# The first chunk's convolution on TensorE as products with diagonals of its taps, copies moved to ScalarE, and new orders on four engines

## The chip, the cores and the metric

The kernel runs on the 8 cores of one Trainium2 chip. Each core takes 2 of the 16 batch rows and runs the same program; the cores exchange nothing. The metric is the device time of the slowest core in microseconds (us).

The engines are TensorE (PE), VectorE (DVE), ScalarE (ACT), GpSimd (POOL) and SyncE (SP, which issues all transfers here). Each works through its own instruction queue in order and waits for the others through semaphores.

## The reference, cut to what matters

```python
# token part: K[b, h, t] for 192 rows (the tokens) and 512 columns, from x = C
dt = exp(log_dt); A = -exp(inv_A_real) + 1j * A_imag
C = (B * C) * (exp(dt * A) - 1) / A
V = exp(dtA[:, :, None] * arange(512))
h = 2 * einsum('chn,hnl->chl', C, V).real
# attention part on the normalised h
qk, vg = x @ qk_w.T, x @ vg_w.T            # q, k: 256 columns each; v, g_out: 512 each
q, k, v = (silu(causal_dwconv(a, w)) for a, w in ...)   # depthwise, 4 taps along time
beta = sigmoid(x @ b_w.T + ...) * 2
g = -exp(A_log) * softplus(x @ a_w.T + dt_bias)
# gated delta rule, per head, over time
S = S * exp(g_t); mem = k_t @ S; delta = (v_t - mem) * b_t
S = S + outer(k_t, delta); o_t = q_t @ S
o = rmsnorm(o) * silu(g_out); h = h + o @ o_w.T
# feed-forward part on the normalised h, weights stored as 4-bit codes with scales
gate, up = h @ dequant(gate_up).T          # 2 x 1408 columns
h = h + rmsnorm((silu(gate) * up) @ dequant(down).T)
```

The depthwise convolution is the part that the change touches: every column of q, k and v is replaced by a sum of four earlier values of itself, each times a tap of that column.

## The kernel before

The 192 tokens of a batch row are cut into three chunks of 64, so that a chunk has 128 rows (2 batch rows of 64). Everything is float32. Each chunk c goes through the same pieces, which are functions in the code:

- `widths`, `inverse`, `turns`, `grown`, `weighted` (the head of the token part; index 0 serves chunk 0, index 1 the two others), then per chunk `angles`, `params` and eight `build` parts on VectorE, which fill a table, with `trig` and `powers` on ScalarE; `tokens` on TensorE multiplies it, `evac` on ScalarE copies the result out, `rows_` on VectorE turns it into rows, and `stats` with GpSimd's `root` gives the layer norm.
- `centred`, `normalise`, `columns`: normalised rows, turned into columns `xT`. `project(c, 0)` and `project(c, 1)` give q and k, and v, into two PSUM banks; `logits` and `rates_`, `gates`, `widen` and `spread` give the decays and betas.
- `taken(c, half)` on ScalarE copies a projection from PSUM to `cb`, which holds 3 old columns ahead of the new 64, and multiplies it by the first tap into `cv`. `conv(c, half)` on VectorE adds the other three taps, 4 tiles each, 12 instructions (L850), and copies the last 3 columns to the front of `cb` for the next chunk (L855). `keys` and `values` apply Silu.
- `norms`, `betas`, `expand`, `masked`, `products`, `relate`, `invert`, `factors` prepare blocks of 16 tokens. Then come four steps of the recurrence: `recur(c, s)` on TensorE and ScalarE, `solve(c, s)` (L973, L975) and `carry(c, s)` (L984) on VectorE.
- `squares`, `output`, `attend` end the attention part; `lifted`, `second`, `hidden(c, 0..5)`, `down_first`, `down` are the feed-forward part.

The feed-forward weights are decoded once, in nine pieces. SyncE loads the codes of piece q into one of two buffers as soon as piece q-2 is completely scaled (`load_codes`). `unpack(q)` on VectorE turns the codes into 8-bit floats (L821 to L823); they are multiplied by their scales in part by `scale(q, first, last)` on VectorE (L830) and in part by `codes` on GpSimd (L1077). Pieces 0 and 1 are scaled by GpSimd alone, four instructions each.

The order of the pieces on each engine is written out by hand in `dve_order`, `act_order`, `pe_order` and `pool_order`; no scheduler moves anything. `before_act` and `before_pe` count the pieces ahead of a piece, from which the waits for shared PSUM banks follow.

## Time and profile before

| | us |
|---|---|
| median of 3 runs | 346.81 |
| lowest and highest | 345.7, 348.03 |
| the profiled execution | 344.51 |
| its span on the slowest core (core 7) | 342.7 |
| spans of the eight cores | 337.0 to 342.7 |
| VectorE busy | 237.9 (69%) |
| TensorE busy | 209.9 (61%) |
| ScalarE busy | 103.2 (30%) |
| GpSimd busy | 42.7 (12%) |

The profile shows one execution. Its span runs from the first to the last instruction of the core; the 1.8 us to the execution's own time lie around it. Positions such as "at 98.86 us" count from the start of the span. PEclk is the TensorE clock that the chip granted, as a share of 2.4 GHz. TensorE runs a float32 product in the trace as two records, so 16 products of the program are 32 records.

### The profile page before, as it was taken

How to read it: one execution, taken by the hardware profiler on the slowest of the kernel's cores; microseconds unless marked ns; L12 is line 12 of the kernel's file. 1: busy time of each engine (PE TensorE's matmuls, PEld its weight loads, DVE VectorE, ACT ScalarE, POOL GpSimd, SP SyncE). 2: the span in 40 equal slices, each digit the busy share in tenths (PEclk: the TensorE clock that was granted, in tenths of full speed). 3: DMA queues.
4: the chain of work that ended last, by engine and by line, in shares of the span. 5: the costliest groups of instructions: out<-in, count | busy, mean ns of one | idle time of the engine just before them, and what ended most of it. 6: DMA issues, size and time to landing. Idle time of an engine off the chain costs nothing.

```text
span 342.7 us, 8743 instructions; the slowest of 8 cores (337.0 to 342.7 us)
## 1 busy us (share of the span) xinstructions
PE 209.9 (61%) x3684; PEld 171.2 (50%) x3684; DVE 237.9 (69%) x616; ACT 103.2 (30%) x228; POOL 42.7 (12%) x65
## 2 busy tenths in 40 slices
PE   0000205829036472896995665989999467989991
PEld 0000204819025331785995652468889355459940
DVE  4989999998987497599999978964759713110201
ACT  4240202478210304157403221154680403041100
POOL 2700052050000004812101000101000000010000
PEclk9999999967655567696997565999999755899997
DMA  7992000000000001240120110000100000000101
GB/s 173 279 230 79 2 0 0 1 1 4 0 2 5 4 0 31 59 85 2 48 50 3 50 50 2 1 2 2 31 2 2 2 5 4 0 2 0 34 0 31
DMA packets 6968, 10.91 MB, mean 32 GB/s; under 512 B 2192, under 2 KB 3472, under 8 KB 6928
## 3 DMA queue, kind: packets, MB, share of 16 engines
q1 hardware_dynamic: 6928, 10.35, 12.5%
q8 instruction: 29, 0.48, 0.6%
q14 instruction: 11, 0.09, 0.1%
HBM read 9.55 MB, written 0.79 MB: 30 GB/s over the span
## 4 chain that ended last, share of the span: by engine, by line
DVE 50%; PE 26%; issue 12%; ACT 5%; DMA 2%; SPq 1%; POOL 1%; DVEq 0%; POOLq 0%; ACTq 0%
PE ps L1361 12%; DVE tab L786 4%; DVE scr L784 3%; DVE scr L934 3%; DVE cv L850 3%; DVE ps L783 3%; PE ps L1451 2%; PE ps L1505 2%; PE ps L1456 2%; PE ps L1467 2%; DVE wgu L830 2%; PE ps L1466 1%; DVE arena L937 1%; DVE scr L937 1%; PE ps L1446 1%
## 5 line engine op out<-in xcount | busy, mean ns | idle before, releaser
L1361 PE MATMUL ps<-x2T,wgu 128*128 128x128 f32 x528 | 64.9, 285 | 1.5 <-ACT cb L1203 0.8
L1361 PEld LDWEIGHTS ps<-x2T,wgu 128*128 128x128 f32 x528 | 63.3, 201 | 2.2 <-ACT cb L1203 1.0
L1373 PE MATMUL ps<-tab 128*32 128x32 f32 x384 | 5.2, 213 | 42.0 <-DVE tab L786 42.0
L1361 PE MATMUL ps<-xT,wqkv 128*128 128x128 f32 x192 | 26.3, 305 | 1.5 <-ACT xT L1185 1.5
L1361 PEld LDWEIGHTS ps<-xT,wqkv 128*128 128x128 f32 x192 | 25.6, 219 | 2.3 <-ACT xT L1185 2.3
L1373 PEld LDWEIGHTS ps<-tab 128*32 128x32 f32 x384 | 4.6, 125 | 43.2 <-issue 37.4
L1017 DVE TENSOR_TENSOR hid<-sg,ps 128x256 f32<-128x256 f32 (+1 forms) x18 | 7.0, 396 | 25.3 <-ACT sg L1319 25.1
L1087 POOL TENSOR_SCALAR stat<-stat 128x1 f32<-128x1 f32 x6 | 1.3, 222 | 162.7 <-DVE stat L841 162.6
L850 DVE SCALAR_TENSOR_TENSOR cv<-cb,consts,cv 128x128 f32<-128x128 f32 x72 | 20.6, 346 | 1.3 <-ACT cv L1206 0.9
L1361 PE MATMUL ps<-wo,arena 128*128 128x512 f32 x24 | 16.0, 828 | 8.6 <-DVE arena L1003 8.6
L1109 ACT ACT_TABLE_LOAD x16 | 20.5, 1283 | 1.0 <-PEq L1524 0.7
L1077 POOL TENSOR_TENSOR wgu<-code,scales 128x704 f32<-128x704 fp8e4 x10 | 16.7, 1688 | 25.8 <-DVE code L823 25.8
L1451 PE MATMUL ps<-arena 32*32 32x32 f32 x256 | 5.6, 234 | 22.5 <-DVE arena L973 21.3
L1505 PE MATMUL ps<-wdn,hid 128*128 128x512 f32 x36 | 18.4, 666 | 0.0
L1356 PE MATMUL ps<-consts,xn 128*128 128x128 f32 x24 | 5.2, 356 | 20.2 <-ACT xn L1176 16.4
L1288 ACT ACTIVATE arena<-ps 128x128 f32<-128x128 f32 x12 | 3.3, 278 | 47.1 <-PE ps L1451 47.1
L1451 PEld LDWEIGHTS ps<-arena 32*32 32x32 f32 x256 | 4.2, 142 | 23.8 <-DVE arena L973 22.3
L1169 ACT ACTIVATE ex<-ps,consts 128x256 f32<-128x256 f32 x12 | 7.0, 678 | 28.3 <-PE ps L1373 28.3
L1319 ACT ACTIVATE sg<-ps 128x256 f32<-128x256 f32 (+1 forms) x18 | 6.3, 365 | 27.7 <-PE ps L1361 27.7
L1361 PEld LDWEIGHTS ps<-wo,arena 128*128 128x128 f32 x24 | 6.2, 271 | 16.8 <-DVE arena L1003 8.9
L1356 PEld LDWEIGHTS ps<-consts,xn 128*128 128x128 f32 x24 | 3.5, 178 | 22.2 <-ACT xn L1176 16.9
L1513 PE MATMUL ps<-wdn,hid 128*128 128x512 f32 x30 | 13.4, 592 | 0.0
(210 smaller groups left out, 472.5 us busy)
## 6 DMA issues: line engine op xcount, KB each, us to landing
wqkv<-in_wqkv SPq DMA_DIRECT2D x1, 2048.0 KB, 13.9
code<-in_gup SPq DMA_DIRECT2D x8, 176.0 KB, 5.9
code<-in_dnp SPq DMA_DIRECT2D x5, 256.0 KB, 3.2
wg<-in_wg SPq DMA_DIRECT2D x1, 1024.0 KB, 19.2
wo<-in_wo SPq DMA_DIRECT2D x1, 1024.0 KB, 11.4
out<-htok SPq DMA_DIRECT2D x24, 32.0 KB, 1.7
scales<-in_gus SPq DMA_DIRECT2D x32, 22.0 KB, 5.6
wdn<-in_x SPq DMA_DIRECT2D x1, 384.0 KB, 6.0
```

The source lines that it names most:

```text
L783: go(dve.tensor_tensor(m1, e[:, :, :, lo:lo + m], a, ALU.mult))
L784: go(dve.tensor_tensor(m2, e[:, :, :, lo - m:lo], b, ALU.mult))
L786: return dve.tensor_tensor(e[:, :, :, lo + m:lo + 2 * m], m1, m2, ALU.subtract)
L850: i = dve.scalar_tensor_tensor(rows(cv[:, m, :]), cb[:, m, :, q:q + TC], taps[:, m, q:q + 1], rows(cv[:, m, :]), ALU.mult, ALU.add)
L934: go(dve.tensor_tensor(pr[:, g], lhs[:, g].unsqueeze(2).to_broadcast(full), rhs[:, g].rearrange("p k j -> p j k").unsqueeze(1).to_broadcas ...
L1077: pool.tensor_tensor(tile, value, scales[:, q % 2, 0:tile.shape[-1]], ALU.mult).then_inc(pool_decoded, 1)
L1109: act.preload_act_table_set(name)
L1361: i = pe.matmul(dst, left(k), right(k), start=(k == 0), stop=(k == n - 1))
L1373: i = pe.matmul(ps[32 * s:32 * s + 32, 0, col:col + NB], e[:, 2:4].rearrange("p r e -> p (r e)"), e[:, 0:2].rearrange("p r e -> p (r e)"), ...
L1451: i = pe.matmul(ps[part, 7, P + DV * u:P + DV * u + DV], tri[c][part, NS * u + s, :], resid[part, u, :], start=True, stop=True)
L1505: pe.matmul(ps[:, 6, :], hid[:, k, :], wdn[:, k, :], start=(k == 0), stop=False)
L1513: i = pe.matmul(ps[:, 6, :], hid[:, k, :], wdn[:, k, :], start=False, stop=(k == KF - 1))
```

## The change

The convolution of chunk 0 (`MIXED = 1`) goes from VectorE to TensorE. `diagonals(0)` on ScalarE writes 32 matrices, the identity scaled by one tap column each, into the part of `wgu` that pieces 2 and 3 of the decoded weights fill later; therefore `scale` and `codes` of these pieces wait for the convolution. `mixed(0, half)` on TensorE multiplies them with four shifted views of `cb` and sums in the PSUM bank that the projection had left. `keys(0)` and `values(0)` read that bank. Chunks 1 and 2 keep the convolution on VectorE. The copy of old columns goes from `conv` to `taken` on ScalarE. In `relate` VectorE writes the masked query product once into `dn`, and the new `related` on ScalarE makes its two masked copies.

All four orders are new. Among the moves: on VectorE `widths(1)` comes before `weighted(0)`, the unpacks and scales of pieces 0 to 6 come much earlier, the builds of chunk 1 stand in the recurrence of chunk 0, and `rows_(1)` comes before `attend(0)`; on TensorE `logits(0)` leads the projections, `hidden(0, 4)` and `hidden(0, 5)` come after the recurrence of chunk 1 and `down(0)` after `normalise(2)`.

```diff
+MIXED = 1
@@ orders, VectorE, a few lines
-            conv(0, 0)
             logits(0)
-            unpack(0)
+            grown(1)
             rates_(0)
-            conv(0, 1)
+            unpack(2)
@@ conv on VectorE
-                            dve.wait_ge(b_tap, NM * c + m + 1)
+                            dve.wait_ge(b_tap, NM * (c - MIXED) + m + 1)
...
-                dve.tensor_copy(cb[:, first_:first_ + 4, :, 0:HIST], cb[:, first_:first_ + 4, :, TC:TC + HIST]).then_inc(kept, 1)
@@ scale on VectorE (and alike codes on GpSimd)
+                if q in (2, 3):
+                    dve.wait_ge(b_conv, 1)
+                    dve.wait_ge(b_vconv, 1)
@@ relate on VectorE
-                for h in range(2):
-                    dve.scalar_tensor_tensor(pb[c][:, :, SUB * h:SUB * h + SUB], kk[:, 1], pair[:, h:h + 1], dn, ALU.mult, ALU.mult).then_inc(k_free, 1)
+                dve.tensor_tensor(dn, kk[:, 1], dn, ALU.mult).then_inc(k_free, 1)
@@ ScalarE
+            def diagonals(c):
+                act.wait_ge(const_in, 16 * N_CONST)
+                act.wait_ge(a_set, 2 * c)
+                for m in range(NM):
+                    for q in range(TAPS):
+                        i = act.activation(diagonal[c][:, m, q], ident, ACT.Copy, scale=taps[:, m, q:q + 1])
+                i.then_inc(b_diag, 1)
             def taken(c, half):
...
+                if c:
+                    kept = (b_hist, b_vhist)[half]
+                    act.activation(cb[:, ms_, :, 0:HIST], cb[:, ms_, :, TC:TC + HIST], ACT.Copy).then_inc(kept, 1)
+                    act.wait_ge(kept, c)
...
-                for m in range(4 * half, 4 * half + 4):
+                for m in range(4 * half, 4 * half + 4) if c >= MIXED else ():
...
+            def related(c):
+                act.wait_ge(k_free, c + 1)
...
+                for h in range(2):
+                    act.activation(pb[c][:, :, SUB * h:SUB * h + SUB], dn, ACT.Copy, scale=pair[:, h:h + 1]).then_inc(k_pb, 1)
@@ TensorE
+            def mixed(c, half):
+                pe.wait_ge(b_diag, c + 1)
+                pe.wait_ge(b_cb, 2 * c + half + 1)
+                for m in range(4):
+                    i = product(rows(ps[:, 5 - half, m * P:(m + 1) * P]), lambda q: diagonal[c][:, 4 * half + m, q], lambda q: cb[:, 4 * half + m, :, q:q + TC])
+                i.then_inc((b_conv, b_vconv)[half], 1)
```

Three places in the orders follow, each before and after. An instruction's line number is that of its own kernel.

TensorE in chunk 0, from `normalise(0)` to the first step of the recurrence. `xT,wqkv` are the projections, `wab` the logits, `arena,consts 128x512` the norms, the three groups of 2 `spread` and `betas`, `32x32 x64` the products, `wg` `opened`. Before:

```order
L1356 MATMUL ps<-consts,xn 128x128 x4
L1361 MATMUL ps<-xT,wqkv 128x128 x16
L1361 MATMUL ps<-wab,xT 128x32 x4
L1361 MATMUL ps<-xT,wqkv 128x128 x16
L1407 MATMUL ps<-arena,consts 128x512
L1415 MATMUL ps<-consts,arena 128x128 x2
L1418 MATMUL ps<-consts,arena 128x128 x2
L1426 MATMUL ps<-consts,arena 128x128 x2
L1361 MATMUL ps<-xT,wg 128x128 x16
L1437 MATMUL ps<-arena 32x32 x64
L1446 MATMUL ps<-arena 32x32 x16
```

After:

```order
L1392 MATMUL ps<-consts,xn 128x128 x4
L1397 MATMUL ps<-wab,xT 128x32 x4
L1397 MATMUL ps<-xT,wqkv 128x128 x32
L1397 MATMUL ps<-cb,wgu 128x128 x16
L1459 MATMUL ps<-consts,arena 128x128 x2
L1462 MATMUL ps<-consts,arena 128x128 x2
L1451 MATMUL ps<-arena,consts 128x512
L1470 MATMUL ps<-consts,arena 128x128 x2
L1481 MATMUL ps<-arena 32x32 x64
L1397 MATMUL ps<-cb,wgu 128x128 x16
L1397 MATMUL ps<-xT,wg 128x128 x16
L1490 MATMUL ps<-arena 32x32 x16
```

The two rows `cb,wgu` are `mixed(0, 0)` and `mixed(0, 1)`; the second and `opened(0)` now stand between the products and the recurrence.

VectorE in chunk 1, from `stats(1, 0)` to the convolution. `code0` and `code1` are the two buffers of codes. Before:

```order
L840 BN_STATS stat<-htok 128x6
L841 BN_AGGR stat<-stat 128x2
L821 TENSOR_SCALAR code0<-code0,shift 128x704
L822 TENSOR_SCALAR scr<-code0 128x704
L823 SCALAR_TENSOR_TENSOR code0<-code0,scr 128x704
L830 TENSOR_TENSOR wgu<-code0,scales 128x704 x3
L850 SCALAR_TENSOR_TENSOR cv<-cb,consts,cv 128x128 x12
```

After, from the last scale of piece 3 on:

```order
L841 TENSOR_TENSOR wgu<-code1,scales 128x704
L829 TENSOR_SCALAR code0<-code0 128x512
L830 TENSOR_SCALAR scr<-code0 128x512
L831 SCALAR_TENSOR_TENSOR code0<-code0,scr 128x512
L841 TENSOR_TENSOR wdn<-code0,scales 128x512 x3
L830 TENSOR_SCALAR scr<-code1 128x512
L831 SCALAR_TENSOR_TENSOR code1<-code1,scr 128x512
L841 TENSOR_TENSOR wdn<-code1,scales 128x512 x2
L709 TENSOR_TENSOR angle<-u1,consts 128x704
```

Piece 2 stood here before; now the end of piece 3, pieces 4, 5 and 6 and `angles(2)` stand between the statistics and the two convolutions.

TensorE from `attend(1)` (`wo,arena`) to the projections of chunk 2. The two groups `wdn,hid` are `down_first(0)` and `down(0)`, `x2T,wgu` is `hidden`. Before:

```order
L1361 MATMUL ps<-wo,arena 128x512 x4
L1505 MATMUL ps<-wdn,hid 128x512 x6
L1513 MATMUL ps<-wdn,hid 128x512 x5
L1356 MATMUL ps<-consts,xn 128x128 x4
L1373 MATMUL ps<-tab 32x32 x64
L1361 MATMUL ps<-x2T,wgu 128x128 x32
L1356 MATMUL ps<-consts,xn 128x128 x4
L1361 MATMUL ps<-wab,xT 128x32 x4
L1361 MATMUL ps<-xT,wqkv 128x128 x32
```

After:

```order
L1397 MATMUL ps<-x2T,wgu 128x128 x24
L1397 MATMUL ps<-wo,arena 128x512 x4
L1409 MATMUL ps<-tab 32x32 x32
L1549 MATMUL ps<-wdn,hid 128x512 x6
L1392 MATMUL ps<-consts,xn 128x128 x4
L1409 MATMUL ps<-tab 32x32 x32
L1397 MATMUL ps<-x2T,wgu 128x128 x32
L1392 MATMUL ps<-consts,xn 128x128 x4
L1557 MATMUL ps<-wdn,hid 128x512 x5
L1397 MATMUL ps<-wab,xT 128x32 x4
L1397 MATMUL ps<-xT,wqkv 128x128 x32
```

`down(0)` moved from behind `down_first(0)` to behind `normalise(2)`, half of `tokens(2)` moved ahead, and `hidden(0, 4)` and `hidden(0, 5)` now stand just ahead of `attend(1)`.

## Rows read from the trace of the kernel before

**Rows 1.** The page: busy time of each engine, and VectorE in 40 slices.

```profile
PE 209.9 (61%) x3684; PEld 171.2 (50%) x3684; DVE 237.9 (69%) x616; ACT 103.2 (30%) x228; POOL 42.7 (12%) x65
...
DVE  4989999998987497599999978964759713110201
```

**Rows 2.** Stages: length, busy PE, PEld, DVE, ACT, POOL (instructions), PEclk, DMA share, GB/s.

```profile
99.00:117.00 18.00, 11.57 (x608) 9.87 (x608) 11.98 (x27) 2.39 (x5) 0.00 (x0) 0.50 0.02 4
...
131.00:141.00 10.00, 3.38 (x13) 2.58 (x14) 4.30 (x5) 3.75 (x6) 7.50 (x10) 0.60 0.29 57
```

**Rows 3.** Timeline, SyncE's issues and the VectorE instruction that waited for codes.

```profile
133.93 0.47 SPq L603 DMA_DIRECT2D code<-in_gup  x1
...
163.86 3.66 SPq L610 DMA_DIRECT2D scales<-in_dns  x8
...
140.90 1.01 DVE L821 TENSOR_SCALAR code<-code,shift 128x704 int32<-128x704 int32 x1 [5.21 <-DMA scales<-in_gus]
```

**Rows 4.** Timeline, GpSimd's codes beside `rates_(0)`, and `rates_(2)`.

```profile
70.55 4.48 POOL L1077 TENSOR_TENSOR wgu<-code,scales 128x704 f32<-128x704 fp8e4 x3 [16.57 <-DVE code L823]
...
70.97 1.12 DVE L872 TENSOR_SCALAR arena<-arena 128x16 f32<-128x16 f32 x1 [0.51 <-ACT arena L1249]
...
72.37 1.21 DVE L875 TENSOR_TENSOR arena<-arena,decay_rate 128x16 f32<-128x16 f32 x1
73.62 1.44 DVE L876 TENSOR_SCALAR arena<-arena 128x16 f32<-128x16 f32 x1
...
239.59 0.17 DVE L872 TENSOR_SCALAR arena<-arena 128x16 f32<-128x16 f32 x1 [0.64 <-ACT arena L1249]
```

**Rows 5.** Timeline of VectorE: `conv(0, 0)` and `unpack(0)`.

```profile
64.19 3.48 DVE L850 SCALAR_TENSOR_TENSOR cv<-cb,consts,cv 128x128 f32<-128x128 f32 x12
...
68.39 0.58 DVE L821 TENSOR_SCALAR code<-code,shift 128x704 int32<-128x704 int32 x1
...
69.57 0.89 DVE L823 SCALAR_TENSOR_TENSOR code<-code,scr 128x704 int32<-128x704 int32 x1
```

**Rows 6.** Groups of ScalarE by form: the scaled copies of `taken`.

```profile
L1206 ACT ACTIVATE cv<-cb,consts 128x128 f32<-128x128 f32 x24 | 7.7, 391 | 0.2
```

**Rows 7.** Timeline of TensorE: `project(0, 1)`, `attend(1)`, `down(0)`, `logits(2)`.

```profile
63.42 3.82 PE L1361 MATMUL ps<-xT,wqkv 128*128 128x128 f32 x32
...
209.71 6.30 PE L1361 MATMUL ps<-wo,arena 128*128 128x512 f32 x8 [4.26 <-DVE arena L1003]
...
220.99 4.45 PE L1513 MATMUL ps<-wdn,hid 128*128 128x512 f32 x10
...
237.15 1.08 PE L1361 MATMUL ps<-wab,xT 128*128 128x32 f32 x8 [0.75 <-ACT xT L1185]
```

**Rows 8.** Timeline of VectorE: first solve and carry, end of `output(0)`, two builds.

```profile
98.86 0.29 DVE L973 TENSOR_TENSOR arena<-ps,arena 128x128 f32<-128x128 f32 x1 [0.20 <-DVE arena L961]
...
101.37 0.29 DVE L984 TENSOR_TENSOR arena<-ps,arena 128x128 f32<-128x128 f32 x1
...
120.55 0.69 DVE L1003 TENSOR_TENSOR arena<-arena,gate 128x512 f32<-128x512 f32 x1
121.15 0.69 DVE L783 TENSOR_TENSOR ps<-tab,ps 128x512 f32<-128x512 f32 x1
...
123.19 0.69 DVE L783 TENSOR_TENSOR ps<-tab,ps 128x512 f32<-128x512 f32 x1
```

**Rows 9.** Chunk 2: VectorE's `relate` and first solve, and `down_first(1)` in the chain.

```profile
257.81 1.16 DVE L908 SCALAR_TENSOR_TENSOR scr<-ps,consts,arena 128x256 f32<-128x256 f32 x2
...
271.62 0.29 DVE L973 TENSOR_TENSOR arena<-ps,tab 128x128 f32<-128x128 f32 x1 [0.20 <-DVE tab L961]
...
288.86 7.66 PE ps L1505 x12
```

**Rows 10.** TensorE in windows: length, busy (records), PEclk, DMA share, GB/s.

```profile
209.00:216.00 7.00, 6.29 (x9) 0.57 0.01 2
...
221.00:226.00 5.00, 5.00 (x36) 1.00 0.01 2
```

More of the change, by code:

```diff
@@ L369, in pool_order, with act_order @@
             down(2)
-        def act_order(sines, trig, powers, params, evac, centred, columns, gates, widen, decays, taken, keys, values, opened, norms, expand, turned, recur,
+        def act_order(diagonals, related, sines, trig, powers, params, evac, centred, columns, gates, widen, decays, taken, keys, values, opened, norms, expand, turned, recur,
                       output, lifted, second, hidden, down):
+            diagonals(0)
+            sines(0)
             trig(0)
-            sines(0)
             powers(0)
@@ L469, in act_order, with pe_order @@
             down(2)
-        def pe_order(tokens, normalise, logits, project, opened, norms, spread, betas, products, recur, attend, second, hidden, down_first, down):
+        def pe_order(tokens, normalise, logits, project, mixed, opened, norms, spread, betas, products, recur, attend, second, hidden, down_first, down):
             tokens(0, 0)
@@ L563, in program @@
                                          "squares", "output", "attend", "hidden", "down"))
-        before_act = counted(act_order, ("sines", "trig", "powers", "params", "evac", "centred", "columns", "gates", "widen", "decays", "taken", "keys",
+        before_act = counted(act_order, ("diagonals", "related", "sines", "trig", "powers", "params", "evac", "centred", "columns", "gates", "widen", "decays", "taken", "keys",
                                          "values", "opened", "norms", "expand", "turned", "recur", "output", "lifted", "second", "hidden", "down"))
-        before_pe = counted(pe_order, ("tokens", "normalise", "logits", "project", "opened", "norms", "spread", "betas", "products", "recur", "attend",
+        before_pe = counted(pe_order, ("tokens", "normalise", "logits", "project", "mixed", "opened", "norms", "spread", "betas", "products", "recur", "attend",
                                        "second", "hidden", "down_first", "down"))
+        diagonal = [wgu[:, :, 2 * UPW:2 * UPW + NM * P].rearrange("p k (m r) -> p m k r", m=NM),
+                    first[:, 0:NM * TAPS * P].rearrange("p (m k r) -> p m k r", m=NM, k=TAPS)]
         def coded(q):
@@ L1325, in down @@
                 act.activation(junk[:], ps[:, 6, :], ACT.Square, accum_out=st[:, 12:13]).then_inc(f_sy, 1)
-            act_order(sines, trig, powers, params, evac, centred, columns, gates, widen, decays, taken, keys, values, opened, norms, expand, turned, recur,
+            act_order(diagonals, related, sines, trig, powers, params, evac, centred, columns, gates, widen, decays, taken, keys, values, opened, norms, expand, turned, recur,
                       output, lifted, second, hidden, down)
@@ L1514, in down @@
                 i.then_inc(f_y, 1)
-            pe_order(tokens, normalise, logits, project, opened, norms, spread, betas, products, recur, attend, second, hidden, down_first, down)
+            pe_order(tokens, normalise, logits, project, mixed, opened, norms, spread, betas, products, recur, attend, second, hidden, down_first, down)
 def kernel(**inputs):
```

241 lines of the change are left out of this document (127 added, 114 removed).

## The prediction

> **What bounds the kernel now.** I read the busy shares and the 40 slices first. VectorE has the largest share, and for the first two thirds of the span its digits are 9 nearly everywhere; they fall only in slices 14 and 17 and from slice 27 on [rows 1]. The table of stages gives the two places: VectorE is busy for 12.0 of 18 us in the first chunk's recurrence and 4.3 of 10 us at 131 to 141 [rows 2]. So until the third chunk's rows leave VectorE at about 233 us the time is VectorE's own work plus a few waits, and work taken off VectorE there counts nearly in full. After that the chain passes through TensorE, ScalarE and VectorE in turn, and the end (from the start of the last recurrence on) is not touched by the change.
>
> The waits of VectorE before 233 us are few: about 5.6 us in the gaps of the first recurrence; 5.2 us on the code transfer at 140.9 [rows 3]; and, less visible, the time in which a VectorE instruction is stretched. The rates of the first chunk show this last kind: three instructions on 16 columns take 1.12, 1.21 and 1.44 us while GpSimd scales weights, and the same line takes 0.17 us in the third chunk [rows 4].
>
> **What is removed from VectorE.** The convolution of the first chunk is two blocks of 12 products, 3.48 us each [rows 5]; with the two small copies behind them 7.2 us go. One of the two masked query writes per chunk goes from VectorE to ScalarE: 0.4 us each, three times. Nothing else is removed; all other VectorE work is only moved.
>
> **What is added.** (a) 32 diagonals on ScalarE at the start. The nearest row is the scaled copy of 128x128, 391 ns each, which overlap so that four take 1.28 us [rows 6]: 32 take 9.6 to 12.5 us, from about 6.5 us on. They delay the first sines and trigonometry from 16 to about 19 us. VectorE now does widths(1), 4.7 us, before it needs them, so I cost this at nothing; without that cover it would be 2 to 3 us. (b) On TensorE two groups of 16 products. In the program's order they are as many as one half of the projection, and such a half takes 3.82 us once TensorE is warm [rows 7]; behind an idle stretch the halves take 5.6 to 6 us. mixed(0,0) stands behind both projections, ends near 70.5 us, and what follows waits for ScalarE until 71.4 us: nothing. mixed(0,1) starts near 86 us after an idle TensorE, 5.6 us, and opened(0) stands behind it and ahead of the first recurrence step: TensorE reaches that step at 95.5 to 99 us. This is the new place at which TensorE could be late. (c) The copies of old columns now stand in ScalarE's queue ahead of the evacuation of the projection, but wait for nothing late: nothing.
>
> **The walk, chunk 0.** Before, the first solve starts at 98.86 us [rows 8]. Up to there VectorE loses 7.2 us of convolution, 0.4 us in relate, and about 4.3 us of stretching in rates and turns (3.3 us in the three rows of rates [rows 4], one at turns). It gains two unpacks of 2.07 us (unpack(1) and unpack(2); one goes from 68.39 to 70.46 us in [rows 5]) and one scale, 0.9 us. And it gains new stretching: GpSimd's first eight code instructions, 1.49 us each [rows 4], now run at 48 to 66 us beside rows, turns, unpack(1), logits and grown(1). Bounds: nothing, if VectorE's work there needs no lock, and 12 us if each microsecond is lost. Eight instructions at about one VectorE instruction let through for each, less the time VectorE would wait for logits anyway (about 1.5 us) and its products in PSUM: I take 5 us. Sum: 98.9 - 7.2 - 0.4 - 4.3 + 5.0 + 5.0 = 97.0, and with the late arrival of turned(0) and TensorE 97.4 us.
>
> What the rows show of this is that a GpSimd instruction and some VectorE instructions exclude one another: L875 ends with the second GpSimd instruction, L876 with the third [rows 4]. The Trainium skill, SBUF — State Buffer, section "Who interferes with whom", says which: VectorE instructions in a two-port mode, or with two SBUF inputs while GpSimd reads SBUF, and the second to issue blocks entirely. This speaks against the new order: by it 6 squarings of grown(1), which read two SBUF operands, would each wait where nothing but 16-column work stood before. The trace agrees with it for the instructions in [rows 4].
>
> **Recurrence 0.** Fillers between the steps grow from unpack(1) and four builds to seven builds, two scales and unpack(3). Before, solve to solve is 3.7 to 5.8 us and a full build costs 2.04 us (start to start [rows 8]). After, two builds stand between the first solve and its carry, which could come 2.5 us after the solve [rows 8]; 3.75 us of builds make it 1.8 us late. The same at the third step (1.7 us), and 0.5 to 0.9 us in the two between. So the last product of the recurrence comes 22.8 us after the first solve, where it was 18.1, and output(0) ends after 28.6 us, where it was 22.4 (98.86 to 121.24 [rows 8]). In exchange the four builds and rows(1) behind output are gone: attend's TensorE products (6.13 us cold before, the like of the 6.30 in [rows 7]) then have VectorE wait about 3 us. stats(1,0) ends at 97.4 + 37.3 = 134.7 us, before 135.7. It now has unpack(2), unpack(3) and five of six scales behind it.
>
> **Chunk 1.** Before, 5.21 us of wait for the codes, 3.7 us of unpack and 3.8 us of scale lay between stats and the convolution at 148.4 [rows 3]. The wait came from the trigger at 133.93 us, when GpSimd had done piece 0; now that is done near 57 us and the wait goes. But the next one appears: piece 5 is requested when scale(3,2,3) ends, at 135.6 us; its issues take some 4.1 us (8 in 3.66 [rows 3]) and it lands 2 us later, 141.8 us, while unpack(4) and scale(4) fill only 3.5 of these 6.2 us. Then unpack, scales, angles(2), unpack(6): conv(1,0) starts at 150.4 us, 2 us later than before. From there to solve(1,0) everything that filled VectorE (pieces 3, 4, 5) is already done: conv 7.2, logits and rates 1.7, then the path keys, norms, widen, spread behind hidden(0,1) on TensorE, betas, expand, products, relate, invert, factors. I get 29.8 us for it; before it was 36.4. Solve(1,0): 180.2 us, before 184.8. Recurrence 1 took 20.7 us to its last product, with scales, unpacks and TensorE's hidden(0,4) and hidden(0,5) between; without these it should take 17.7 us, near the 17.25 of the bare third one [rows 9]. Its last product is at 197.9, output(1) ends at 203.6, and attend(1) starts on TensorE there, before 209.71 [rows 7]: 6.1 us gained. hidden(0,4) and hidden(0,5), 5.7 us, fit just before it.
>
> **Chunk 2.** From attend(1) TensorE runs on to logits(2) in both: 27.4 us before [rows 7]; in the new order 26.6, as down(0), 4.45 us, stands where TensorE waits for no one. logits(2) is at 230.2, before 237.15: 6.95 us gained. Behind it norms(2) comes ahead of hidden(1,2), and products(2) ahead of hidden(1,3), which held relate(2) until 257.81 [rows 9]; relate comes 1.5 us sooner, less its 0.4 us: 1.6 us more, bounded by hidden(1,3) to (1,5) that still stand ahead of the recurrence on TensorE. The rest is alike, down_first(1) ahead of attend(2) too (7.66 us in the chain [rows 9]).
>
> **The sum.** 6.95 + 1.6 = 8.5 us. The profiled execution took 344.51 us, 1.8 more than its span of 342.7; it would become 336.0. The median of before is 346.81, so the time should be 338.3 us; I say 338. Ends of the unknown terms: stretching 0 to 12 us, of which the wait for piece 5 does not return anything, against my 5; TensorE late at the first recurrence by 0 to 2.4 us; recurrence steps by 2 us. Together about 5 us on either side: 333 to 343.
>
> **Rivals.** R1, the lock. Stretching of 9 to 12 us instead of 5, and again beside scale(4) and scale(5), with TensorE late at the first recurrence: 4 to 6 us of the gain go. Time 343 to 346, no change. For it: L872 and its like [rows 4]; against: part of that stretch VectorE works in PSUM. R2, the waits vanish further than I walk: the code wait, all the convolution and the gaps of the recurrence count in full (7.2 + 5.2 + 1.2 and some 3 of gaps), as they would if conv(1,0) starts when its columns are ready, at 147 us. Time 330 to 333. R3, slower. The change makes TensorE's stretch from attend(1) to project(2) its own bound, some 35 us without a pause. Its rate there is that of the clock: attend(1) ran its 8 records in 6.30 us and the 10 of down(0) in 4.45 [rows 7], with a granted clock of 0.57 and 1.00 in the windows around them [rows 10]: mostly 1.2 GHz in the one, 2.4 GHz in the other. Ahead of attend(1) stands the recurrence, and there it is 0.50, as in the first chunk [rows 2]. If it stayed low until project(2) ends, 27 us at full clock would take up to twice that; from 8.5 us of such work at the low level on, the gain is gone, and at 14 us the time is 352. Against it: before, the clock was back to full within 7 us of attend(1), and the new order gives that stretch fewer pauses. R4, that the change does not relieve VectorE at all, has no room: the 24 products are gone.
>
> **Chances.** Forecast (334 to 342) 0.55; R2 0.15; R1 0.23; R3 0.07. A measurement of this kernel can tell about 1% from no change, that is 343.3 and 350.3. Faster takes the forecast, R2 and a fifth of R1's share: 0.75. Same 0.19; slower 0.06. The range that holds 8 in 10 reaches into R2 and R1: 331 to 344.5.
>
> **What would show it.** Right: no wait for codes at unpack(2); a new one of 2 to 4 us at unpack(5); grown(1) taking 8 us or more where it took 5.5; first solve at about 97, conv(1,0) at about 150, solve(1,0) at 180, attend(1) on TensorE at 204, logits(2) at 230. Wrong: the first solve after 100 with TensorE the engine waited for; recurrence 0 longer than 25 us; attend(1) held by hidden(0,5); or the third chunk's relate not sooner relative to logits(2).

## The result and the profile after

The changed kernel takes 334.64 us (median of 4 runs, 332.53 to 336.12), the kernel before on the same chip 346.58 (4 runs). The ratio is 0.965, with an interval of 0.958 to 0.971: 12 us faster, where the prediction had 8.5 (346.81 to 338.3). The 334.64 lies in the range of 331 to 344.5. In the profiled executions the spans are 342.7 and 334.3 us, only 8.4 apart; that execution took 336.12 us and is the longest of the four. Run again in two more jobs, the changed kernel took 332.05 us and 332.96 us (the latter a ratio of 0.969, 0.967 to 0.972). The kernel before had medians of 342.2 to 347.4 us in the different jobs, so below times are compared within one job, and jobs by their ratios. In one job six of seven runs of the changed kernel, and several of the kernels beside it, were disturbed (some cores at a lower granted clock) and are left out; the 332.05 us is the seventh.

The page after, busy time of each engine and VectorE in 40 slices, answers to [rows 1]:

```profile
PE 219.8 (66%) x3748; PEld 182.2 (54%) x3748; DVE 227.2 (68%) x583; ACT 115.8 (35%) x264; POOL 43.2 (13%) x65
...
DVE  4989999999999995798897499805689314101201
```

VectorE lost 10.7 us of work and its share hardly fell, since the span shrank as well. Of the two hollows of before, slice 14 is a 9 now and slice 17 a 7; the 5 in slice 16 is the wait ahead of `attend(0)`, and the 4 in slice 23 is new: the recurrence of chunk 1, whose fillers are done earlier. The stages that answer to [rows 2] and [rows 10]:

```profile
99.00:117.00 18.00, 9.00 (x512) 7.96 (x512) 17.42 (x35) 1.39 (x5) 0.00 (x0) 0.50 0.12 24
131.00:141.00 10.00, 3.22 (x12) 2.42 (x13) 7.76 (x15) 3.40 (x6) 5.56 (x8) 0.60 0.22 60
209.00:216.00 7.00, 7.00 (x99) 5.41 (x98) 6.41 (x10) 3.02 (x4) 0.00 (x0) 0.86 0.01 2
221.00:226.00 5.00, 5.00 (x16) 2.58 (x16) 0.00 (x0) 1.22 (x4) 0.00 (x0) 0.82 0.00 0
```

In the recurrence of chunk 0 VectorE works 17.4 of 18 us instead of 12.0. From 195 to 227 us TensorE has no pause at all.

ScalarE's 32 diagonals, from the timeline (start, length, engine, line, operation), and GpSimd's codes beside VectorE's first stretch, which answer to [rows 4] and [rows 6]:

```profile
7.19 9.50 ACT L1208 ACTIVATE wgu<-consts 128x128 f32<-128x128 f32 x32 [1.13 <-DMA shift<-in_shift]
...
59.51 6.08 POOL L1086 TENSOR_TENSOR wgu<-code,scales 128x704 f32<-128x704 fp8e4 x4 [1.95 <-DVE code L831]
93.08 1.52 POOL L1086 TENSOR_TENSOR wgu<-code,scales 128x704 f32<-128x704 fp8e4 x1 [27.49 <-PE ps L1397]
```

```profile
54.72 1.45 DVE L703 TENSOR_SCALAR u<-wdn 128x128 f32<-128x128 f32 x1
56.20 1.74 DVE L829 TENSOR_SCALAR code<-code,shift 128x704 int32<-128x704 int32 x1
...
59.69 1.36 DVE L873 COPY arena<-arena 128x16 f32<-128x16 f32 x1
...
61.16 1.37 DVE L875 SCALAR_TENSOR_TENSOR arena<-arena 128x16 f32<-128x16 f32 x1
...
62.77 1.43 DVE L722 TENSOR_SCALAR wdn<-wdn 128x128 f32<-128x128 f32 x1
...
64.56 1.63 DVE L725 SCALAR_TENSOR_TENSOR ps<-ps,wdn 128x128 f32<-128x128 f32 x5
...
93.16 2.20 DVE L841 TENSOR_TENSOR wgu<-code,scales 128x704 f32<-128x704 fp8e4 x1
```

Six of VectorE's instructions are lengthened beside GpSimd's eight, by 1.2 to 1.35 us each (L703, L829, L873, L875, L722, and L818 earlier: 7.3 us together; alone they take 0.23, 0.58, 0.17, 0.17, 0.23 and 1.03 us). The five of L725 run beside the same GpSimd instructions at their 0.33 us: one of their operands and their result lie in PSUM. Not every instruction with two SBUF operands is caught: L721 stands right between two that are and takes its 0.28 us. The six squarings L728, which the prediction feared for, began at 66.55, when GpSimd was done (65.59).

TensorE, which answers to [rows 7]; the first row is the projections, the two rows `cb,wgu` are the convolution, the rows behind them `hidden(0, 4)` with `hidden(0, 5)`, `attend(1)`, `hidden(1, 0)` with `hidden(1, 1)`, and `logits(2)`:

```profile
59.11 10.11 PE L1397 MATMUL ps<-xT,wqkv 128*128 128x128 f32 x64
69.05 3.74 PE L1397 MATMUL ps<-cb,wgu 128*128 128x128 f32 x32
...
86.35 6.56 PE L1397 MATMUL ps<-cb,wgu 128*128 128x128 f32 x32 [3.96 <-ACT cb L1225]
...
194.57 7.21 PE L1397 MATMUL ps<-x2T,wgu 128*128 128x128 f32 x48
201.62 3.60 PE L1397 MATMUL ps<-wo,arena 128*128 128x512 f32 x8
...
212.56 8.82 PE L1397 MATMUL ps<-x2T,wgu 128*128 128x128 f32 x64
...
226.79 0.97 PE L1397 MATMUL ps<-wab,xT 128*128 128x32 f32 x8
```

VectorE at the milestones: first solve, `attend(0)`, `unpack(5)`, `conv(1, 0)`, the first solves of chunks 1 and 2, `relate(2)` ahead of the last. They answer to [rows 3], [rows 8] and [rows 9]:

```profile
98.73 0.29 DVE L979 TENSOR_TENSOR arena<-ps,arena 128x128 f32<-128x128 f32 x1 [0.20 <-DVE arena L967]
...
131.02 0.69 DVE L1013 TENSOR_TENSOR htok<-htok,ps 128x512 f32<-128x512 f32 x1 [3.23 <-PE ps L1397]
...
139.64 0.43 DVE L830 TENSOR_SCALAR scr<-code 128x512 int32<-128x512 int32 x1 [1.94 <-DMA scales<-in_dns]
...
148.66 1.52 DVE L861 SCALAR_TENSOR_TENSOR cv<-cb,consts,cv 128x128 f32<-128x128 f32 x5
...
177.17 0.29 DVE L979 TENSOR_TENSOR arena<-ps,arena 128x128 f32<-128x128 f32 x1 [0.20 <-DVE arena L967]
...
246.91 1.14 DVE L915 SCALAR_TENSOR_TENSOR scr<-ps,consts,arena 128x256 f32<-128x256 f32 x2 [0.55 <-PE ps L1481]
...
261.19 0.29 DVE L979 TENSOR_TENSOR arena<-ps,tab 128x128 f32<-128x128 f32 x1 [1.01 <-PE ps L1490]
```

The first solve is where it was (98.86 before, 98.73 now). What was won there is not time but work done by then and the waits behind: `conv(1, 0)` starts as late as before (148.66, before 148.37), with pieces 2 to 5 of the codes done and piece 6 unpacked. The gain appears behind it: 7.6 us at the first solve of chunk 1 (184.8 to 177.17), 10.4 at `logits(2)` (237.15 to 226.79) and still 10.4 at the first solve of chunk 2 (271.62 to 261.19).

### The profile page after: what moved, and what is told of

The parts are those of the page before. It is cut to its first block, busy times and chain, and to the rows that moved or that the text cites. A ratio compares the mean times of both kernels' runs of the same rounds, so it can differ in the third digit from the quotient of the medians.

```text
span 334.3 us, 8906 instructions; the slowest of 8 cores (327.6 to 334.3 us)
## 1 busy us (share of the span) xinstructions
PE 219.8 (66%) x3748; PEld 182.2 (54%) x3748; DVE 227.2 (68%) x583; ACT 115.8 (35%) x264; POOL 43.2 (13%) x65
## 4 chain that ended last, share of the span: by engine, by line
PE 33%; DVE 19%; issue 12%; ACT 6%; SPq 1%; DMA 1%; POOLq 0%; POOL 0%; DVEq 0%; ACTq 0%
PE ps L1397 18%; PE ps L1549 4%; DVE cv L861 3%; PE ps L1557 3%; PE ps L1495 2%; DVE tab L794 2%; PE ps L1500 2%; DVE scr L792 1%; PE ps L1511 1%; PE ps L1490 1%; DVE scr L940 1%; DVE ps L791 1%; DVE wdn L841 1%; PE ps L1510 1%; DVE arena L979 1%
## 5 line engine op out<-in xcount | busy, mean ns | idle before, releaser
L1397 PEld LDWEIGHTS ps<-x2T,wgu 128*128 128x128 f32 x528 | 64.5, 205 | 2.7 <-issue 1.1
L1409 PE MATMUL ps<-tab 128*32 128x32 f32 x384 | 6.2, 229 | 47.2 <-DVE tab L794 46.4
L1409 PEld LDWEIGHTS ps<-tab 128*32 128x32 f32 x384 | 5.3, 141 | 48.6 <-issue 44.0
L1086 POOL TENSOR_TENSOR wgu<-code,scales 128x704 f32<-128x704 fp8e4 x10 | 15.8, 1602 | 58.7 <-DVE code L831 31.2
L1549 PE MATMUL ps<-wdn,hid 128*128 128x512 f32 x36 | 18.7, 676 | 0.0
L861 DVE SCALAR_TENSOR_TENSOR cv<-cb,consts,cv 128x128 f32<-128x128 f32 x48 | 13.8, 348 | 4.3 <-ACT cv L1228 4.0
L1557 PE MATMUL ps<-wdn,hid 128*128 128x512 f32 x30 | 14.7, 640 | 0.0
L1397 PE MATMUL ps<-wo,arena 128*128 128x512 f32 x24 | 13.3, 705 | 1.2 <-DVE arena L1009 1.2
L1397 PE MATMUL ps<-cb,wgu 128*128 128x128 f32 x64 | 10.3, 336 | 4.0 <-ACT cb L1225 4.0
L1397 PE MATMUL ps<-xT,wg 128*128 128x128 f32 x96 | 12.4, 292 | 0.0
L1549 PEld LDWEIGHTS ps<-wdn,hid 128*128 128x128 f32 x36 | 7.5, 217 | 8.9 <-issue 8.8
## 6 DMA issues: line engine op xcount, KB each, us to landing
wo<-in_wo SPq DMA_DIRECT2D x1, 1024.0 KB, 10.7
```

Of the source, the lines that this page charges most:

```text
L861: i = dve.scalar_tensor_tensor(rows(cv[:, m, :]), cb[:, m, :, q:q + TC], taps[:, m, q:q + 1], rows(cv[:, m, :]), ALU.mult, ALU.add)
L1086: pool.tensor_tensor(tile, value, scales[:, q % 2, 0:tile.shape[-1]], ALU.mult).then_inc(pool_decoded, 1)
L1397: i = pe.matmul(dst, left(k), right(k), start=(k == 0), stop=(k == n - 1))
L1409: i = pe.matmul(ps[32 * s:32 * s + 32, 0, col:col + NB], e[:, 2:4].rearrange("p r e -> p (r e)"), e[:, 0:2].rearrange("p r e -> p (r e)"), ...
L1549: pe.matmul(ps[:, 6, :], hid[:, k, :], wdn[:, k, :], start=(k == 0), stop=False)
L1557: i = pe.matmul(ps[:, 6, :], hid[:, k, :], wdn[:, k, :], start=False, stop=(k == KF - 1))
```

## The experiments

**1. The new functions in the old orders, and the old convolution in the new orders.** The first keeps the conversion alone:

```diff
 # the orders of before, with only these added
+            diagonals(0)              # ScalarE, first
+            related(c)                # ScalarE, behind expand(c)
             project(0, 1)
+            mixed(0, 0)
...
             betas(0)
+            mixed(0, 1)
```

> The kernel before with the new functions (first chunk's convolution on TensorE, query copies and old columns on ScalarE) but with the old orders on all engines; the new pieces stand at the nearest place of the old orders. Theory A (VectorE's freed time counts only if the orders let something else fill it): in the old order ScalarE's gates(0) stands behind keys(0), and keys(0) now waits for the products on TensorE until about 71 us, so rates(0) and expand(0) come no sooner than before, the 7.2 us end as idle time of VectorE ahead of expand(0), and the wait of 5.2 us for the codes stays: 345 to 347 us, ratio to before 0.995 to 1.00. Theory B (work taken off VectorE counts in full wherever it stands): 339 to 340 us, ratio 0.98.

It took 344.28 us against 342.21 of the kernel before: ratio 1.006, 1.003 to 1.009. That is just above Theory A's 0.995 to 1.00 and far from Theory B's 0.98. The 7.2 us that VectorE has less to do gave way to waits of 7.13 and 5.16 us, where the kernel before has 0.51 and 1.25, and the first solve came at 102.56 us, 3.7 later than before. Its timeline, TensorE's first product with diagonals and VectorE behind it:

```profile
67.78 3.74 PE L1397 MATMUL ps<-cb,wgu 128*128 128x128 f32 x32
```

```profile
74.78 0.17 DVE L882 TENSOR_SCALAR arena<-arena 128x16 f32<-128x16 f32 x1 [7.13 <-ACT arena L1273]
...
89.33 1.14 DVE L915 SCALAR_TENSOR_TENSOR scr<-ps,consts,arena 128x256 f32<-128x256 f32 x2 [5.16 <-PE ps L1481]
```

The rates wait for ScalarE's `gates(0)`, which stands behind `keys(0)`, and `keys(0)` waits for the products; `expand(0)` waits for TensorE, which does `mixed(0, 1)` and `opened(0)` first. The second kernel is the opposite:

```diff
-MIXED = 1
+MIXED = 0
 # VectorE
             rates_(0)
+            conv(0, 0)
             unpack(2)
+            conv(0, 1)
```

> The new orders, but the first chunk's convolution back on VectorE (no diagonals, no products; the two halves stand behind rates(0) and unpack(2)); the rest as in the changed kernel. Theory A (the new orders and the freed time each give a part): the first solve comes later by 7.2 us less what the late product and scale(2) cost the changed kernel there, some 3 us, so 338 to 340 us, ratio to before 0.975 to 0.98. Theory C (the orders give all, and the convolution on TensorE only trades VectorE's time for a wait on TensorE): 334 to 336 us, ratio 0.965 to 0.97.

337.21 us, ratio 0.985 (0.975 to 0.994). That lies between the two theories. The changed kernel stands at 0.965 and 0.969, so the orders without the conversion bring about 1.5%, the conversion in them some 2% more, 5 to 7 us by the medians; the interval of this kernel alone is 3 us to either side. Half of its convolution, and its first solve, 6.8 us later than in the changed kernel:

```profile
69.53 3.48 DVE L860 SCALAR_TENSOR_TENSOR cv<-cb,consts,cv 128x128 f32<-128x128 f32 x12
...
105.49 0.29 DVE L978 TENSOR_TENSOR arena<-ps,arena 128x128 f32<-128x128 f32 x1 [0.20 <-DVE arena L966]
```

The two parts are not a sum: the conversion alone is worth nothing (0.6% lost), in the new orders it counts for most of its 7.2 us (6.8 at the first solve).

**2. `hidden(0, 4)` and `hidden(0, 5)` back in the recurrence.**

```diff
+            hidden(0, 4)
             recur(1, 0)
             recur(1, 1)
+            hidden(0, 5)
             recur(1, 2)
             recur(1, 3)
-            hidden(0, 4)
-            hidden(0, 5)
```

> The changed kernel with hidden(0,4) back ahead of the second chunk's recurrence and hidden(0,5) inside it on TensorE, as before (VectorE's hidden(0,2) moves ahead of the recurrence, as TensorE's bank needs it). Theory D (their place just ahead of attend(1) gives a part of the gain: they no longer lengthen the recurrence, they fill TensorE's idle time behind it, and attend(1) runs on a clock already raised, 3.60 us instead of 6.30): attend(1) takes about 6 us again and ends some 5 us later, 339 to 341 us. Theory E (only VectorE's order matters): 334 to 335.5 us.

339.26 us, ratio 0.991 (0.988 to 0.994): this kernel loses over 2% against the changed one. VectorE's first solve in chunk 1 and `attend(1)`:

```profile
184.13 0.29 DVE L979 TENSOR_TENSOR arena<-ps,arena 128x128 f32<-128x128 f32 x1 [7.35 <-PE ps L1490]
```

```profile
207.39 5.17 PE L1397 MATMUL ps<-wo,arena 128*128 128x512 f32 x8 [5.95 <-DVE arena L1009]
```

Two effects show. VectorE waits 7.35 us at the first solve and 3.99 at the third, where the changed kernel has 0.20 and 1.04. And `attend(1)` takes 5.17 us behind an idle stretch, 3.60 behind the `hidden` groups. The loss is not all the place of the two groups. VectorE's own `hidden(0, 2)` was moved as well, behind `factors(1)`, and TensorE stood still for 3.52 us for it before it could begin `hidden(0, 4)` at 176.92; that group then took 6.75 us. In the kernel before, with the two groups in the same places on TensorE, `hidden(0, 4)` began at 178.04 without such a wait, took 3.74 us, and VectorE waited 0.20 us at the first solve. So about half of the 7.35 us comes with the moved `hidden(0, 2)`; how much of the 2% the place alone is worth was not measured. The second effect needs no such care: `attend(1)` took 3.60 us in each of the eleven profiled executions with the two groups just ahead of it, and 6.30, 6.32 and 5.17 in the three without (the kernel before, the old orders and this one).

**3. The second half of the products earlier.** `mixed(0, 1)` goes behind `betas(0)`, and its copy `taken(0, 1)` behind `keys(0)` on ScalarE.

> The changed kernel with the second half of the convolution earlier: taken(0,1) behind keys(0) on ScalarE, mixed(0,1) behind betas(0) on TensorE, ahead of the products. Theory F (what held the first solve at 98.73 us was the product mixed(0,1) at 92.9 us, which released values(0), turned(0) and at the same moment GpSimd's and VectorE's scale of piece 2, which then blocked one another): mixed(0,1) ends near 81 us on a raised clock, scale(2,0,1) takes 0.9 instead of 2.2 us, the first solve comes near 97 us and the time falls by 1.3 to 2 us, 332.5 to 333.5. Theory G (the gain is taken back at attend(0) or at the wait for piece 5): 334 to 335.

331.8 us, ratio 0.970 (0.964 to 0.976). VectorE's scale of piece 2 is free, but another instruction is caught:

```profile
80.56 1.59 DVE L769 TENSOR_TENSOR tab<-power,angle 128x64 f32<-128x64 f32 x1
...
94.11 0.89 DVE L841 TENSOR_TENSOR wgu<-code,scales 128x704 f32<-128x704 fp8e4 x1
```

Because GpSimd's `codes(2, 0, 1)` waits for the end of these products, it moved with them and met L769, alone 0.27 us. The first solve came at 98.23 us, where Theory F had about 97: as a forecast of a gain it failed. The kernel ran again, beside two others and the changed kernel.

> The changed kernel itself, so that the three kernels run with it can be compared on one chip. By its first runs the ratio to the kernel before is 0.965 (interval 0.958 to 0.971); with a kernel before at 342.2 us, as in the last runs, that is 330.2 us.

> early_mixed once more (the second half of the convolution's products behind betas(0), its copy behind keys(0)), now beside the changed kernel. In its first profile the products ended at 80.2 instead of 92.9 us and the scale beside GpSimd took 0.89 instead of 2.20 us, but another VectorE instruction took 1.59 instead of 0.27 us and the first solve came at 98.23, where it was 98.73 us. Theory F, the lock only moves with GpSimd's instruction and TensorE was late by about half a us: a ratio of 0.997 to 1.000 to the changed kernel. Rival G, the late products cost what the walk missed (1.3 us) and more behind it: 0.990 to 0.995.

The changed kernel took 332.05 us, this one 331.73 to 333.21 (ratio 0.959, 0.952 to 0.966). With one undisturbed run of the changed kernel no difference can be told, and the first solve lies at 98.2 us in both of its profiles, against 97.7 to 98.7 in those of the changed kernel: Theory F as it was put the second time. In the second profile it was L780 that GpSimd met (1.58 instead of 0.38 us). TensorE's lateness, which the walk had charged with 0.4 us, is no bound of its own.

**4. GpSimd's codes beside the builds.**

```diff
             build(0, 1)
+            inverse(1)
+            unpack(0)
             build(0, 2)
             build(0, 3)
-            inverse(1)
+            unpack(1)
...
             turns(1)
-            unpack(1)
-            logits(0)
             grown(1)
+            logits(0)
 # GpSimd: root(0, 0) behind all eight codes
```

> All eight of GpSimd's first code instructions run beside the table builds, which read one operand in PSUM: inverse(1) and unpack(0) go behind build(0, 1), unpack(1) behind build(0, 3), root(0, 0) behind the codes, and grown(1) takes the place of unpack(1) as what VectorE does until the logits come. Theory L, the stretched instructions (the copies and products of the rates, one unpack, grown(1), rows: 6.9 us over their times alone) are the lock's: they go back to 0.17 to 0.7 us, and the builds stay at 0.69. What that gives: the rows end 0.7 us later (2.0 for the unpack less 1.4 of stretch), and from the projection on the chain through TensorE and ScalarE ends last, so VectorE stands still for about 5 us ahead of the masked keys and of expand(0); the time is that of the changed kernel within 1 us. Rival M, the chain is not what ends last there, and the 6.9 us count: 5 to 6 us faster (ratio 0.982 to 0.985 to the changed kernel). Rival N, the builds are stretched instead: they take over 0.8 us each and nothing is gained or 2 us are lost.

It took 337.12 to 340.02 us in three runs, ratio 0.977 (0.970 to 0.983): slower than the changed kernel, by more than any of the three theories had. On VectorE, one part of a build beside GpSimd, `unpack(1)`, the rows, and what had been stretched:

```profile
37.62 0.69 DVE L791 TENSOR_TENSOR ps<-tab,ps 128x512 f32<-128x512 f32 x1
...
39.67 1.74 DVE L829 TENSOR_SCALAR code<-code,shift 128x704 int32<-128x704 int32 x1
...
43.20 2.08 DVE L831 SCALAR_TENSOR_TENSOR code<-code,scr 128x704 int32<-128x704 int32 x1
...
56.14 1.25 DVE L815 STREAM_TRANSPOSE scr<-ex 128x1024 f32<-128x1024 f32 x1 [2.45 <-ACT ex L1178]
...
66.41 0.17 DVE L873 COPY arena<-arena 128x16 f32<-128x16 f32 x1
...
74.27 0.29 DVE L742 TENSOR_SCALAR ps<-wdn 128x128 f32<-128x128 f32 x1 [3.67 <-ACT wdn L1137]
```

The lock part of Theory L holds: with nothing on GpSimd the rates take 0.17 us, and the builds stand at 0.69 beside it. The rest fell. `unpack(1)` was itself caught, three times (5.6 us instead of 2.07), and `unpack(0)` no longer covered ScalarE's copy of the rows, so VectorE waited 2.45 us. The rows came 7.5 us later. Behind them VectorE had less to do, but a part of that went into a wait of 3.67 us for ScalarE at `weighted(1)` (L742), and the first solve came at 103.53, 4.8 us later. Then the same with a different order on TensorE:

> codes_early, and the chain behind it shortened: mixed(0, 0) stands on TensorE ahead of project(0, 1), mixed(0, 1) behind betas(0), and unpack(3) fills VectorE's wait ahead of masked(0). Theory L: keys(0) comes some 3 us sooner, expand(0) with it, unpack(3) is done in the wait and gone from the recurrence: the first solve at 94 to 96 us instead of 98.7, and 2 to 4 us faster than the changed kernel (0.988 to 0.994). Rival: the other half of the projection, 3.7 us later, is needed as soon as the keys (the norms, values), and the first solve stays within 1 us of 98.7: no change.

340.76 us, ratio 0.982 (0.979 to 0.986), first solve at 106.36: a miss of both. `keys(0)` started on ScalarE at 77.90 instead of 78.32 us, so nearly nothing was won there, and `unpack(3)`, 2.1 us, was now ahead of the first solve. GpSimd's two instructions on pieces 2 and 3 followed the earlier products and caught two of VectorE's in `params(1)`, L774 (1.54 instead of 0.21 us) and L775 (1.63 instead of 0.29). That `project(0, 1)` came too late, as the rival had it, the trace does not show: VectorE's longest wait behind it is 0.54 us.

**5. Only GpSimd's four instructions on piece 1 moved.**

```diff
             def codes(q, first_, last_):
                 pool.wait_ge(unpacked, q + 1)
+                if q == 1:
+                    pool.wait_ge(r_r, 1)
```

> The changed kernel once more, as the measure for the two kernels run with it: 0.959 to 0.968 of the kernel before.

> GpSimd's four instructions on piece 1 of the codes, which ran at 59.5 to 65.6 us beside the rates and the growth, wait for the first solve's residual (97 to 99 us) and run beside the table builds of the recurrence; nothing else is edited. In codes_early the builds stood at 0.69 us with GpSimd at work. Theory L, the lock: L873, L875 and L722 go back from 1.36, 1.37 and 1.43 to about 0.2 us, and the scale of piece 2 from 2.20 (1.46 in another execution) to 0.89; of these 4.5 us not all counts, as the masked keys are ready 1.3 us after VectorE would then reach them: the first solve at 95 to 97 us against 97.7 to 98.7, and the time 1 to 2.5 us shorter (ratio to the changed kernel 0.993 to 0.997). Rival O, the stretch only moves: four VectorE instructions with two SBUF operands in the recurrence (the products with the state's decay, the keys' sums) take 1.2 us more each, and the recurrence is as much longer: no change or slower. Rival P: piece 3 of the codes lands late, as its request now follows at about 105 us, and unpack(3) waits.

The changed kernel: 332.96 us, 331.99 to 333.33. This one: 334.3, 333.91 to 334.57 (ratio 0.974, 0.972 to 0.977): 1.3 us slower, with no overlap of the runs. VectorE's rates, the first solve, the first builds and the second solve:

```profile
59.24 0.17 DVE L873 COPY arena<-arena 128x16 f32<-128x16 f32 x1
...
75.80 0.69 DVE L892 TENSOR_TENSOR arena<-cv,arena 128x512 f32<-128x512 f32 x1 [1.08 <-ACT arena L1268]
...
95.88 0.29 DVE L979 TENSOR_TENSOR arena<-ps,arena 128x128 f32<-128x128 f32 x1 [0.20 <-DVE arena L967]
...
96.77 1.79 DVE L792 TENSOR_TENSOR scr<-tab,coef 128x256 f32<-128x256 f32 x1
...
99.22 1.06 DVE L791 TENSOR_TENSOR ps<-tab,coef 128x256 f32<-128x256 f32 x1
100.20 1.78 DVE L792 TENSOR_TENSOR scr<-tab,coef 128x256 f32<-128x256 f32 x1
...
105.01 0.29 DVE L979 TENSOR_TENSOR arena<-ps,arena 128x128 f32<-128x128 f32 x1
```

The first solve is 2.8 us earlier (95.88 against 98.71 in the changed kernel of this job), and the second solve is where it was (105.01 against 104.94). Of the 2.8 us, 1.0 stands already at the rows (48.14 against 49.09), where the edit can't have acted yet, and the projections were 0.85 us shorter in this execution. The first two builds are the ones with two operands in SBUF, table and coefficients; GpSimd caught them three times. Rival O: what was saved at the rates was paid at the builds, and more. Counted from the rows to the last solve this kernel takes 68.1 us and the changed one 67.1, about the 1.3 us by which it is slower. The last kernel waits for the first carry instead, `pool.wait_ge(r_st, 1)`, with these builds done:

> codes_late with one word changed: GpSimd's instructions on piece 1 wait for the first carry instead of the first solve, that is until build(1, 0) and build(1, 1), which read two SBUF operands (table and coefficients) and took 1.79 instead of 0.57 us there, are done. The builds behind them read a table in SBUF and a factor in PSUM. Theory L: first solve at 95 to 97 us as in codes_late, second solve 6.2 to 6.6 us behind it (9.1 in codes_late), builds with a PSUM operand at 0.69 us, at most one instruction with two SBUF operands stretched; what is saved at the rates is kept: 1 to 2.5 us faster than the changed kernel, a ratio to the kernel before of 0.960 to 0.966 where the changed kernel had 0.969 with codes_late. Rival O: the stretch falls on the later builds or the scales and the recurrence ends where it did: 0.969. Rival P: unpack(3) waits for its codes, or the second chunk's wait for piece 5 grows: 0.969 or more.

332.73 us, 331.87 to 333.52 (ratio 0.964, 0.955 to 0.972, to a kernel before that ran at 346.79 in this job). The builds are free, one product with the decay is caught:

```profile
97.79 0.29 DVE L979 TENSOR_TENSOR arena<-ps,arena 128x128 f32<-128x128 f32 x1 [0.20 <-DVE arena L967]
...
98.68 0.57 DVE L792 TENSOR_TENSOR scr<-tab,coef 128x256 f32<-128x256 f32 x1
...
104.22 1.00 DVE L981 TENSOR_TENSOR arena<-arena 128x128 f32<-128x128 f32 x1
```

From first to last solve it is 18.2 us (17.5 in the changed kernel, 20.3 in `codes_late`). But the first solve came 1.9 us later than in `codes_late`: TensorE's projections took 9.73 us there and 8.74 in `codes_late`, and VectorE waited 1.16 us for the keys and 1.52 for `turned(0)`. With the stretch gone, VectorE waits for that chain instead. The kernel can't be told from the changed one, which did not run beside it.

**6. TensorE's own bound behind `attend(1)`.** `down(0)` goes ahead of `hidden(1, 0)` on three engines, `hidden(1, 1)` behind `norms(2)` and `hidden(1, 2)` behind `products(2)`.

> A try at what bounds the changed kernel from attend(1) on, TensorE without a pause: the first chunk's down(0) goes ahead of hidden(1, 0), on all engines; hidden(1, 1) goes behind norms(2) and hidden(1, 2) behind products(2), where TensorE waits for 1.9 us each. Ahead of logits(2) TensorE then has 3.7 us less. Theory: the logits come 2.5 to 3 us sooner, of which the four hidden groups between the products and the recurrence give part back, as TensorE is as full there as before: 1 to 2.5 us faster. Rival: TensorE, not the chain, sets when the third recurrence starts; the moved groups fall into it, the first solve of the third chunk comes at the same time and nothing is gained; or some of the 7.4 us at the raised clock is lost.

333.7 us, 333.47 to 333.94 (ratio 0.973, 0.970 to 0.975), against 332.96 (331.99 to 333.33): 0.7 us slower, the rival. `conv(2, 0)` starts 3.1 us sooner (at 232.02 in the changed kernel), the first solve of chunk 2 doesn't (260.27):

```profile
228.94 3.58 DVE L861 SCALAR_TENSOR_TENSOR cv<-cb,consts,cv 128x128 f32<-128x128 f32 x12 [2.35 <-ACT cv L1228]
...
260.76 0.29 DVE L979 TENSOR_TENSOR arena<-ps,tab 128x128 f32<-128x128 f32 x1 [1.41 <-PE ps L1490]
```

VectorE waits for TensorE there in both (1.41 and 1.35 us). So up to that solve TensorE's queue decides, with these groups in either order; that no other order would help is not shown. None of the kernels beats the changed one by more than the runs can tell.

## Why the prediction was right, and where it missed

**Held.** VectorE was the bound in chunk 0, and work taken off it counted there: experiment 1 gives the conversion 5 to 7 us by the medians for the 7.2 us of [rows 5]. The diagonals took 9.50 us (9.6 to 12.5 said) and `widths(1)` hid them: `weighted(0)` started with no wait. The codes' wait of [rows 3] went, and the new one came at piece 5, 1.94 us (2 to 4 said). From `conv(1, 0)` to the first solve of chunk 1 it is 28.5 us (29.8 said), and recurrence 1 took 17.5 us to its last product (17.7 said).

**The first solve: 97.4 said, 98.73 measured.** The failed step is the new stretching, put at 5 us. The profile has 8.6: the 7.3 above and 1.31 at the scale at 93.16, which the walk did not have, because it placed all of GpSimd's new work at 48 to 66 us; `codes(2, 0, 1)` waits for the last product and starts with VectorE's own scale. Of this, 2.4 us (L703 and L829) lay ahead of logits that came only at 59.3, and cost next to nothing; `grown(1)` took 6.3 us, not 8 or more. `mixed(0, 1)` ended at 92.9 us, having taken 6.56 and not 5.6. The other two profiles of the changed kernel have the solve at 97.7 and 98.7.

**Recurrence 0: 28.6 us said, 26.0 measured** (98.73 to 124.77). Here the term was too large: the fillers between the steps were to push the last product from 18.1 us behind the first solve to 22.8; it ended after 20.4 (at 119.15), and the rest took 5.6 us, where I had 5.8. This outweighed the first solve: `stats(1, 0)` ended at 133.45, 134.7 said.

**`attend(1)`: a gain that wasn't in the sum.** I had moved it from 209.71 to 203.6 at its old 6.30 us. It started at 201.62 and took 3.60 us, the level of 2.4 GHz:

```profile
177.00:195.00 18.00, 11.69 (x610) 10.18 (x611) 11.02 (x35) 3.68 (x9) 0.00 (x0) 0.51 0.02 4
195.00:210.00 15.00, 15.00 (x130) 10.61 (x130) 14.39 (x25) 4.88 (x9) 1.60 (x3) 0.90 0.00 1
```

The granted clock is 0.51 from 177 to 195 us and 0.90 from 195 to 210. One of my signs of being wrong did occur: `output(1)` ended at 200.24, so `hidden(0, 5)` held `attend(1)` for 1.4 us. The two `hidden` groups that now stand before it took the low stretch (48 records in 7.21 us), and `attend(1)` found the clock raised. Experiment 2 shows it from the other side, 5.17 us behind an idle stretch. That is 2.7 us beyond the walk, for which no term stood. R3 had the clock on its list but with the opposite sign.

**Behind `logits(2)`: 1.6 us said, 0.1 measured.** This step failed. By `logits(2)` the profile has gained 10.4 us, where I had 6.95; from there `relate(2)` came 0.5 us sooner and not 1.5 (20.1 us instead of 20.7), and the first solve of chunk 2 not sooner at all: 34.4 us behind `logits(2)`, before 34.5. VectorE waits 1.01 us for TensorE at that solve, where it waited 0.20 for its own work, so the bound that I had named, `hidden(1, 3)` to `hidden(1, 5)` ahead of the recurrence, took nearly all of it. Experiment 6 met the same bound.

**The sum.** Down to `attend(2)` the gain in the profile is 10.4 us (299.99 to 289.56), not 8.5. The last 2.0 of it are lost behind: from `attend(2)` to the end it takes 44.7 us, before 42.7. I had said that the end is not touched. In the two other profiles of the changed kernel it is 42.7 us, and the products of `hidden(2)` take 19.92 us where this execution took 21.67, with a granted clock of 1.00 against 0.90 from 290 to 318 us. So that loss is this execution's clock and no effect of the change. That the profiled execution took 336.12 us, where the sum had 336.0, is luck: a first solve 1.3 us late and a missing 1.5 us behind `logits(2)` against a shorter recurrence and `attend(1)`, and the slow end on top. The medians say what the change brings: 12 us gained, or 10 in a later job, where 8.5 were forecast. That is 334.64 us instead of 338.3, near the edge towards R2 (330 to 333).

**The cited rule.** The rule from the Trainium skill, SBUF — State Buffer, section "Who interferes with whom", was weighed as speaking against the order. The traces agree with it for the instructions that are shown: caught were those with two SBUF operands (L792 with `coef` 1.79 instead of 0.57 us, L981 1.00 instead of 0.28), or copies and products with a scalar within SBUF (L873, L722); not caught were L791 with its factor in PSUM and L725. The exception is L721, with two SBUF operands, which got through between two that were caught. Only the squarings that I named from it were out of GpSimd's reach.

## What to carry to other kernels

Work taken off the engine that is busiest can be worth nothing while the queues keep their order: here the waits behind it grew by more (7.2 us removed, waits of 7.1 and 5.2 us in their place), and only an order that fills them made it count. An exclusion between two engines is not removed by moving one of them; list the bounding engine's instructions that were not caught (here those with an operand in PSUM) and put the other engine's work beside these alone, and even then ask what is late next. And where a dense group of TensorE's must run anyway, try it just ahead of a product that others wait for: here it took the low clock upon itself, and that product ran in 3.60 us instead of 6.30.

## What the runs showed of the hardware

- One GpSimd product of 128x704 (1.5 us) beside VectorE adds about 1.2 us to one VectorE instruction within SBUF, however short: a copy of 128x16 goes from 0.17 to 1.36 us. It can be less (0.7 at L981, 0.5 at one L791 of `codes_late`), and L721 and L874 got through. Placed beside three unpacking instructions in a row it adds 1.2 us to each (1.74, 1.72, 2.08), and GpSimd's own eight took 13.51 us instead of some 12.1.
- The same 64 records of the first projections took 8.74 (`codes_late`), 9.40 (`codes_early`), 9.59, 9.73 (`codes_after_carry`) and 10.11 us in five executions, with the same work ahead of them on TensorE. They run at 6 to 7 records a microsecond and then at 11, and the step comes near 62 us in the shortest and at 65 in the longest. The granted clock reads 1.00 throughout in both, so what sets the step stays open; transfers don't explain it, as the kernel before has it near 61 us with none running. The 1.4 us are the size of what the moves of experiment 5 were to bring.
- Products with diagonals run at the rate of any others: 32 records in 3.74 us at the raised clock, and 5.83 to 6.63 behind an idle stretch.
